# Two transformer layers on one core: first attention head's loads on two queues, norm by chunks, gates spread over the expert loop

## The chip, the cores and the metric

One core of one Trainium2 chip runs the whole program. The metric is the device time of one execution in microseconds (us). The engines are called PE (TensorE, matrix products, with its weight loads as PEld), DVE (VectorE), ACT (ScalarE), POOL (GpSimd) and SP (SyncE); a name with a q behind it (SPq, ACTq) is the engine's queue issuing a DMA. PSUM is the memory of 8 banks into which PE writes.

## What is computed

x has 2048 tokens of 128 features. Two layers follow each other, each with a mixing half and an expert half, and the result is added to x with a gate:

```
h = layernorm(x)*(1+ca)+sa ; x = x + ga*SSM(h)            # layer 0: conv, selective scan (16 states), gate
h = layernorm(x)*(1+cb)+sb ; x = x + gb*MoE0(h)           # 8 experts, top 2, at most 308 tokens each, silu
h = layernorm(x)*(1+ca)+sa ; x = x + ga*attention(h)      # layer 1: 16 heads of 8 features, rotary, softmax over 2048 keys
h = layernorm(x)*(1+cb)+sb ; x = x + gb*MoE1(h)           # 8 experts, top 2, no limit, gelu
```

sa, ca, ga, sb, cb, gb come from a small product of a condition vector ("modulation"), whose gates ga, gb are kept at 0.25 or more in size.

## The kernel before

Features lie on the 128 partitions, tokens along the free dimension, in NC=4 chunks of C=512 (or 16 tiles of 128). Each engine has a program of its own, written out by hand; semaphores order them (`pe.wait_ge(ln_sq_ready, n + 1)` waits until that count is reached). What stands behind a waiting instruction on its engine waits too.

**Norms.** `layer_norms` (PE L725, ACT L1118, DVE L1549) takes chunks through mean (PE L736), centre (DVE L1564), square (ACT L1125), var (PE L749, one column per tile), std (ACT L1134, Sqrt), rstd (DVE L1573), spread (PE L758), normed (DVE L1583), scaled (ACT L1142). `ln_steps` (L509) interleaves the parts: a part "behind" by 2 works on chunk s−2 in step s. LN0 and LN1 run as one stream, with the modulation (PE L716) behind the second mean; `busy` (L720) are filler products that no one reads, two ahead of each var in the later norms. LN3 comes after `combine` (DVE L1796: `total` L1802 per tile, `add` L1807 per chunk), for which PE turns the summed expert rows back (L1088).

**Scan inputs.** `ssm_inputs` (ACT L1146) applies Silu, Abs (L1158), copies (L1160), Exp (L1161) and Ln, and a table load of ScalarE stands ahead of the first use of a function after another.

**Experts.** `place` (DVE L1685) gives each of the 39 blocks of 128 rows its expert and its token rows: `lane_hot` (L1752) with PE's L1005, `passed`/`tile_expert` (L1753 to L1756), in layer 0 the gates (L1759 to L1761, `gate_wide`), then the rows (L1765 to L1768, `get_row`). POOL gathers a block's rows by indirect DMA (`get`, L1483) and later sends its results (`send`, L1490); SP loads the experts' weights (L685, L688). In layer 0 PE first spreads the gates (`spread_gates` L1009, 32 products into banks 0 to 3), ACT copies them (L1296), PE runs ten fillers, and then `sparse` (L1018) loops over the blocks: `turn` (L1027), `up` (L1037), `down` (L1049). Meanwhile DVE finds each expert's smallest kept gate by counting in rounds (`keep_capacity` L1816, `count_round` on PE L1052), until `gates_turned` and `pair_gates`.

**Attention.** The scores' shift is the exact row maximum, so each head h has a first pass of 64 "maxima" (PE L902, L903, L907: 128 queries by 512 keys; ACT L1249 copies one of two, DVE L1922 or L1926 reduces) and a second one of scores (L919), exponentials (ACT L1257) and values (L928) over 16 steps kt. The maxima of head h+1 run inside the steps of head h, LEAD=8 half steps ahead. Row maxima go from DVE (L1902) to POOL (`max_parts` L1456, L1458), are turned into rows by PE (`row` L909, L913) and ACT (L1241), and go by DMA into the query stack (`load_rows`, SP L624). `ROWS_AFTER = (6, 12)` says after which steps of head h the two rows of head h+1 are made. For head 0 everything of this comes first: SP stores q and k to DRAM (L606, L599), and q is loaded back in copies (`first_q` L547 by ACT, second half by SP; `load_k` L535 by SP). POOL makes the negative of q (L1439), copies values (L1446) and adds a bias to xT (L1471) ahead of its first row maxima. The maxima of head 0 use the banks of `FIRST_BANKS` and two places of `above_next`.

The order of SP around head 0 is:

```
store_q(0); load_k(0); store_q(1); store apart keys; first_q(1); load_q, load_k(1)
load_rows(0, half 0); load_q, load_k(2); load_rows(0, half 1); load_q, load_k(3)
```

## Time and profile before

| | |
|---|---|
| median of 3 runs | 1269.69 us (1266.83 to 1274.02) |
| the profiled execution | 1275.93 us, its span 1273.9 us |
| mean granted PE clock | 0.942 of full |
| busy share of the span | PE 88%, DVE 69%, ACT 63%, POOL 25% |
| chain that ended last | PE 63%, issue 10%, DVE 9%, ACT 7%, DMA 6%, POOL 3% |
| of it by line | L928 17%, L919 15%, L907 10%, L1257 5%, L1037 4%, L1049 4% |

The chain of waits is followed back from the last instruction to what released each. A timeline row has the start, the length, engine, line, operation, what is written and read, and in brackets how long the engine was idle before and what released it. Consecutive instructions of a kind are one row (x4).

### The profile page before, as it was taken

What the parts mean: (1) busy time and instruction counts of PE and PEld (TensorE: products, weight loads), DVE (VectorE), ACT (ScalarE), POOL (GpSimd) and SP (SyncE); (2) the same over time, 40 slices, a digit from 0 to 9 for tenths busy, and PEclk for the clock granted to TensorE, in tenths of its full rate; (3) what the DMA queues carried; (4) which work ended last, traced back from release to release, by engine and by line L of the source; (5) the groups of instructions that cost most, each with busy time, mean ns of one, the idle gap of its engine ahead of it and who ended that gap; (6) DMA issues with size and microseconds to landing.
All of it is one profiled execution on the core that took longest, in us unless ns stands there. A gap on an engine that the chain in (4) does not pass through costs nothing.

```text
span 1273.9 us, 21302 instructions
## 1 busy us (share of the span) xinstructions
PE 1125.3 (88%) x7754; PEld 549.1 (43%) x7758; DVE 875.9 (69%) x1621; ACT 808.0 (63%) x1197; POOL 312.8 (25%) x312
## 2 busy tenths in 40 slices
PE   7846779697986579999999999999999999988985
PEld 5512227497963123333333333333333332376875
DVE  2499984664038778888888888888888881253223
ACT  2653323174544458888888988888888889441222
POOL 0069850278725300000000000000000000005773
PEclk9969997798899779999999999999999999987998
DMA  2055510386641320011101111011110100006984
GB/s 100 1 173 188 206 52 31 127 270 212 193 157 59 113 65 11 26 36 36 36 8 30 36 35 36 6 31 36 36 34 4 32 4 3 3 34 221 292 259 134
DMA packets 50347, 107.16 MB, mean 84 GB/s; under 512 B 9796, under 2 KB 12132, under 8 KB 49860
## 3 DMA queue, kind: packets, MB, share of 16 engines
q1 hardware_dynamic: 44896, 94.61, 23.0%
q0 software_dynamic: 4992, 10.23, 2.8%
q8 instruction: 62, 1.02, 0.3%
q10 hardware_dynamic: 356, 0.97, 0.2%
q14 instruction: 41, 0.34, 0.1%
HBM read 92.41 MB, written 12.94 MB: 83 GB/s over the span
## 4 chain that ended last, share of the span: by engine, by line
PE 63%; issue 10%; DVE 9%; ACT 7%; DMA 6%; POOL 3%; SPq 1%; ACTq 0%; DVEq 0%; POOLq 0%
PE psum L928 17%; PE psum L919 15%; PE psum L907 10%; ACT probs L1257 5%; PE psum L1037 4%; PE psum L1049 4%; DMA x_got<-xtok_dram,get_row 3%; PE psum L758 2%; PE psum L736 2%; PE psum L1027 2%; DVE ssm_h L1647 1%; PE psum L749 1%; POOL y_dram L1490 1%; DMA y_in<-y_dram 1%; PE psum L723 1%
## 5 line engine op out<-in xcount | busy, mean ns | idle before, releaser
L1257 ACT ACTIVATE probs<-psum 128x1024 f32<-128x1024 f32 x512 | 496.2, 1023 | 53.9 <-PE psum L919 53.7
L1926 DVE TENSOR_REDUCE tile_max<-psum 128x1 f32<-128x512 f32 x720 | 466.4, 685 | 71.7 <-PE psum L907 66.0
L907 PE MATMUL psum<-k_stack,q_stack 64*128 64x512 bf16 x994 | 332.1, 387 | 18.8 <-DMA q_stack<-q_dram 15.6
L919 PE MATMUL psum<-q_stack,k_stack 64*128 64x512 bf16 x1024 | 284.1, 381 | 7.9 <-DMA q_stack<-shift_rows 4.1
L928 PE MATMUL psum<-probs,v_head 128*32 128x512 f32 x2048 | 272.8, 605 | 0.6 <-ACT probs L1257 0.6
L907 PEld LDWEIGHTS psum<-k_stack,q_stack 64*128 64x128 bf16 x994 | 89.8, 94 | 281.7 <-DVE tile_max L1926 123.7
L1456 POOL TENSOR_TENSOR max_parts<-row_max,no_shift 128x8 bf16<-128x8 f32 x32 | 6.4, 199 | 599.1 <-DVE row_max L1902 599.1
L919 PE MATMUL psum<-q_stack,k_ext 64*128 64x512 bf16 x512 | 144.6, 380 | 0.0
L919 PE MATMUL psum<-q_stack,ln_xc 64*128 64x512 bf16 x512 | 136.8, 376 | 0.0
L1249 ACT ACTIVATE ln_xn<-psum 128x512 f32<-128x512 f32 x150 | 89.3, 597 | 44.9 <-PE psum L907 16.4
L1483 POOL DMA_INDIRECT x_got<-xtok_dram,get_row x78 | 79.6, 1021 | 110.2 <-issue 60.8
L1922 DVE CUSTOM_DVE_ANT_0 proj_o<-psum,ln_xn 128x512 f32<-128x512 f32 x150 | 101.2, 682 | 3.0 <-issue 2.2
L919 PEld LDWEIGHTS psum<-q_stack,k_stack 64*128 64x128 bf16 x1024 | 70.1, 94 | 58.7 <-ACT probs L1257 34.4
L1490 POOL DMA_INDIRECT y_dram<-o_rows,put_row x78 | 81.1, 1039 | 35.2 <-ACT o_rows L1316 14.2
L1037 PE MATMUL psum<-x_cols,w1r 128*128 128x128 f32 x624 | 87.6, 287 | 0.2 <-ACT x_cols L1309 0.2
L1049 PE MATMUL psum<-w2r,hid 128*128 128x128 f32 x624 | 85.1, 281 | 1.9 <-ACT hid L1324 1.5
L1037 PEld LDWEIGHTS psum<-x_cols,w1r 128*128 128x128 f32 x624 | 81.2, 203 | 0.4 <-issue 0.4
L1405 POOL TENSOR_TENSOR h0T<-dtuT,ssm_b 128x1024 f32<-128x1024 f32 x32 | 76.9, 2415 | 17.6 <-DVE dtuT L1624 7.7
L1335 ACT ACTIVATE hid<-psum 128x512 f32<-128x512 f32 x39 | 23.3, 597 | 90.0 <-PE psum L1037 90.0
L1049 PEld LDWEIGHTS psum<-w2r,hid 128*128 128x128 f32 x624 | 78.6, 198 | 2.3 <-issue 2.2
L812 PE MATMUL psum<-ssm_g,mats 128*128 128x512 f32 x128 | 62.9, 616 | 11.5 <-POOL ssm_g L1379 6.4
L928 PEld LDWEIGHTS psum<-probs,v_head 128*32 128x32 f32 x2048 | 40.4, 108 | 70.1 <-issue 68.6
(273 smaller groups left out, 1268.4 us busy)
## 6 DMA issues: line engine op xcount, KB each, us to landing
w1r<-w SPq DMA_DIRECT2D x78, 256.0 KB, 3.8
w2r<-w SPq DMA_DIRECT2D x78, 256.0 KB, 3.6
ssm_b<-bc_dram SPq DMA_DIRECT2D x32, 512.0 KB, 3.7
k_stack<-k_dram SPq DMA_DIRECT2D x60, 120.0 KB
y_in<-y_dram SPq DMA_DIRECT2D x16, 256.0 KB, 4.7
q_stack<-q_dram SPq DMA_DIRECT2D x30, 96.0 KB
bc_p<-bc_dram SPq DMA_DIRECT2D x5, 512.0 KB, 5.2
k_stack<-k_dram SPq DMA_DIRECT2D x30, 80.0 KB
```

What stands on the lines that cost most here:

```text
L907: mm(bank, queries, k_stack[rows, u, keys:keys + C], start=True, stop=True).then_inc(s1_ps, 1)
L919: return mm(psum[:, 2 * slot + side, :], k[side_rows(side), kt * 128:(kt + 1) * 128], q_stack[side_rows(side), u, part, at:at + C], start= ...
L928: i = mm(psum[32 * j:32 * j + VM, 7, :], v_head[:, u, kt, :], probs[:, kt % 4, j * C:(j + 1) * C], start=kt == 0, stop=kt == KT - 1)
L1037: j = mm(psum[:, n % 3, hc * 128:(hc + 1) * 128], w1r[:, k, hc * 128:(hc + 1) * 128], x_cols[:, n % COL_RING, :], start=True, stop=True)
L1049: j = mm(psum[:, 6 + n % 2, 0:128], hid[:, n % 2, hc, :], w2r[:, k, hc, :], start=hc == 0, stop=hc == HC - 1)
L1249: f(above_next[:, n % 2, :], psum[:, bank_of(hs, p), :], ACT.Relu).then_inc(above_ready, 1)
L1257: f(probs[:, kt % 4, hf * HALF:(hf + 1) * HALF], banks(2 * slot, 2), ACT.Exp, scale=SCALE).then_inc(p_ready, 1)
L1405: g.tensor_tensor(ssm_dBu[:, n % 2, :], half(dtuT, hf), ssm_b[:, n % B_RING, :], ALU.mult).then_inc(dBu_ready, 1)
L1483: g.indirect_dma_start(x_got[:, k, :], None, xtok_dram, bass.IndirectOffsetOnAxis(get_row[:, i:i + 1], 0)).then_inc(got[k], 16)
L1490: g.indirect_dma_start(y_dram, bass.IndirectOffsetOnAxis(put_row[:, i:i + 1], 0), o_rows[:, k, :], None).then_inc(put[k], 16)
L1922: v.tensor_tensor_reduce(proj_o[:, r % 2, :], bank, above_next[:, r % 2, :], 1.0, LOWEST, ALU.add, ALU.max, top).then_inc(s1_read, 1)
L1926: v.tensor_reduce(top, bank, AX.X, ALU.max).then_inc(s1_read, 1)
```

## The change

1. Start: a zero tile `nothing`; PE runs 20 products on it before it waits for its parameters. Dummy activations (`table`) ask for ScalarE's tables early.
2. LN3: `turn_back` per chunk, DVE's `total` and `add` become parts of `ln_steps`; no fillers in that norm.
3. MoE 0: `spread_gates` moves into the loop, eight products behind each of the first four `down`, into bank 3; ACT copies a chunk after `columns(i+2)`; the count starts two rounds later.
4. `place`: the rows ahead of `passed`, `tile_expert` and the gates, in both layers. The fillers ahead of the wait for the rows (14 in layer 0, 10 in layer 1).
5. Head 0: six banks, three places, `store_q(0)` on ACT's queue, one side of `first_q(0)` on ACT and one on SP, `row(0,0)` in the middle of the maxima, the second row's load on ACT's queue. LEAD 4 half steps (eight maxima less ahead), rows after steps 8 and 14.

```diff
-FIRST_BANKS = (4, 5, 6, 1, 3)
-LEAD = 8
-ROWS_AFTER = (6, 12)
+FIRST_BANKS = (4, 5, 6, 1, 3, 7)
+LEAD = 4
+ROWS_AFTER = (8, 14)
+FIRST_ROW = SN // 2 + 12
+ABOVE = 3
...
-        above_next = ln_xn
+        above_next = [ln_xn[:, 0, :], ln_xn[:, 1, :], rope_sin[:, 0, :]]
...
 # SP, attention
-                store_q(0)
                 sp.wait_ge(k_stored, 32)
                 sp.wait_ge(stacks_clear, 3)
                 load_k(sp, 0, 0)
-                store_q(1)
+                sp.wait_ge(q_stored[0], 32)
+                first_q(sp, 0, (1,))
+                sp.wait_ge(first_q_in[0], 16 * FIRST_Q_LOADS)
+                store_q(sp, 1)
...
-                load_rows(0, 0, 0, 3)
+                load_rows(sp, 0, 0, 0, 3)
                 load_q(sp, 2, 2)
                 load_k(sp, 2, 2)
-                load_rows(0, 0, 1, 4)
 # PE, norms
-                    if first and not (routed is not None and c >= 2):
+                    if returned is None and first and not (routed is not None and c >= 2):
                         busy(psum[:, 4 + c, 128:C], 2)
...
+                if returned is not None:
+                    ln_steps(first, len(sources), (var, 3), (spread_rstd, 4), (back, 0), (mean, 1))
 # PE, attention
                 for p in range(SN):
...
+                    if p == FIRST_ROW:
+                        row(0, 0, 0, 0)
                     maxima(0, 0, p)
                 for p in range(RING):
                     maxima(1, 1, p)
-                pe.wait_ge(v_all_ready, TILES)
-                for hf in range(2):
-                    row(0, hf, hf, hf)
+                row(0, 1, 1, 1)
                 for p in range(RING, 2 * LEAD):
                     maxima(1, 1, p)
 # PE, experts
                 pe.wait_ge(tok_copied, NC * layer + NC)
+                busy(psum[:, 0, :], 10 if layer else 14)
                 pe.wait_ge(rows_ready, layer + 1)
-                if layer == 0:
-                    pe.wait_ge(gates_step, 1)
-                busy(psum[:, 0, :], 10)
                 turn(0)
...
                     down(i)
-                    if layer == 0 and i % 2 and i // 2 < ROUNDS:
-                        count_round(i // 2)
+                    if layer == 0 and i < NC:
+                        spread_gates(i)
+                    if layer == 0 and i % 2 and 0 <= i // 2 - COUNT_LATER < ROUNDS:
+                        count_round(i // 2 - COUNT_LATER)
 # PE, the program
+            pe.wait_ge(constants_ready, 1)
+            busy(psum[:, 6, :], 20, nothing)
             pe.wait_ge(params_in, 48)
             layer_norms(0, xT, h0T)
...
             place(0)
-            spread_gates()
             sparse(0)
-            layer_norms(3, xT)
+            layer_norms(3, xT, returned=0)
 # ACT
+            def table(kind):
+                k = next(asked)
+                f(table_out[:, k:k + 1], eps_col[:], kind)
...
                     f(chunk(uT, c), chunk(conv_y, c), ACT.Silu).then_inc(u_ready, 1)
+                table(ACT.Exp)
...
                     if m:
                         mid(m - 1)
+                    if m == NC + 3:
+                        store_q(act, 0)
...
+                table(ACT.Exp)
                 act.wait_ge(stacks_clear, 3)
                 act.wait_ge(q_stored[0], 32)
-                first_q(act, 0)
+                first_q(act, 0, (0,))
...
                 for p in range(SN):
+                    if p == FIRST_ROW:
+                        row(0, 0, 0, 0)
                     if FIRST_MAXIMA[p][3] == APART:
                         above(0, p)
                 above(1, 0)
-                for hf in range(2):
-                    row(0, hf, hf, hf)
-                above(1, GROUP)
+                row(0, 1, 1, 1)
+                load_rows(act, 0, 0, 1, 4)
...
                     if i + 2 < BLOCKS:
                         columns(i + 2)
+                    if 1 <= i <= NC:
+                        spread(i - 1)
 # DVE
+                ln_steps(first, len(sources), (total, 0), (add, 1), (normed, 5), (centre, 2), (rstd, 4))
...
             def keep_capacity():
-                dve.wait_ge(gates_step, 1)
+                dve.wait_ge(gates_step, NC)
```

The other `table` calls: Sqrt at the head of each `layer_norms`, Silu at that of `ssm_inputs`, Exp ahead of `route`'s Exp and Silu or Gelu behind it. `load_rows`, `store_q` and `first_q` are the same loads and stores as before with the issuing engine as an argument.

## Rows read from the trace of the kernel before

**Rows 1.** Windows: length, busy us (instructions) per engine, granted PE clock, DMA share, GB/s

```profile
45.00:52.00 7.00, 7.00 (x19) 3.64 (x18) 1.26 (x3) 5.16 (x8) 0.00 (x0) 0.76 0.00 1
...
505.00:545.00 40.00, 39.82 (x326) 12.59 (x324) 35.58 (x67) 35.69 (x44) 1.06 (x5) 1.00 0.10 29
1071.80:1080.10 8.30, 8.16 (x70) 1.54 (x64) 0.00 (x0) 7.70 (x9) 0.00 (x0) 1.00 0.01 2
```

**Rows 2.** Timeline of the start: start us, length us, engine, line, operation

```profile
8.47 3.75 PE L736 MATMUL psum<-xT,mats 128*128 128x512 f32 x4 [8.47 <-DMA xT<-xT_in]
...
12.01 5.12 PE L716 MATMUL psum<-silu_c,wmod 128*128 128x1 f32 x24
...
25.67 1.71 PE L749 MATMUL psum<-mats,ln_sq 128*128 128x1 f32 x8
...
36.73 0.95 PE L749 MATMUL psum<-mats,ln_sq 128*128 128x1 f32 x8
...
39.62 0.95 PE L749 MATMUL psum<-mats,ln_sq 128*128 128x1 f32 x8
```

**Rows 3.** Timeline, start of MoE 0

```profile
234.51 0.48 DVE L1753 TENSOR_TENSOR passed<-tiles_run,place_c 128x312 f32<-128x312 f32 x1
...
235.63 0.28 DVE L1759 TENSOR_TENSOR rt_eq<-masks 128x128 f32<-128x128 f32 x1
...
237.42 0.19 DVE L1765 SCALAR_TENSOR_TENSOR vacant<-psum,place_c 128x39 f32<-128x39 f32 x1
...
237.56 6.55 PE L1014 MATMUL psum<-mats,ln_xc 128*128 128x128 f32 x32 [2.61 <-DVE ln_xc L1761]
...
246.16 3.96 PE L723 MATMUL psum<-ident_b 128*128 128x512 bf16 x10 [2.06 <-ACT h0T L1296]
```

**Rows 4.** Timeline, the scan's inputs on ScalarE

```profile
64.12 1.28 ACT L1161 ACT_TABLE_LOAD   x1
```

**Rows 5.** One line: sends of MoE 0, 256 to 267 us

```profile
L1490 POOL DMA_INDIRECT y_dram<-o_rows,put_row x5: 987/987/999, 256.4 to 266.6; - x5
```

**Rows 6.** One line of code: w1 products of MoE 0's last blocks

```profile
L1037 PE MATMUL psum<-x_cols,w1r x32: 274/275/276, 345.4 to 352.0; 128*128 128x128 f32 x32
```

**Rows 7.** DMA issues at 238 to 242 us: count, median us to landing

```profile
x_got<-xtok_dram,get_row POOLq DMA_INDIRECT x2, 5.0
```

**Rows 8.** Timeline of the third norm

```profile
365.25 2.59 ACT L1342 ACTIVATE y_sum<-y_in,pair_gate 128x128 f32<-128x128 f32 x8 [0.64 <-DMA y_in<-y_dram]
...
381.54 1.16 PE L758 MATMUL psum<-mats,ln_rstd 128*128 128x128 f32 x8 [0.87 <-DVE ln_rstd L1573]
```

**Rows 9.** Timeline, head 0

```profile
415.87 1.22 ACTq L553 DMA_DIRECT2D q_stack<-q_dram  x1
...
419.76 0.58 ACTq L555 DMA_DIRECT2D q_stack<-q_dram  x1
...
424.93 1.04 PE L907 MATMUL psum<-k_stack,q_stack 64*128 64x512 bf16 x4 [15.64 <-DMA q_stack<-q_dram]
...
432.61 5.45 POOL L1471 TENSOR_SCALAR xT<-xT,gated_bo 128x2048 f32<-128x2048 f32 x1
...
450.84 0.22 PE L913 MATMUL psum<-ident_b,max_parts 128*16 128x128 bf16 x1
...
465.05 0.61 PE L919 MATMUL psum<-q_stack,k_stack 64*128 64x512 bf16 x2 [4.14 <-DMA q_stack<-shift_rows]
```

**Rows 10.** One line: first products of apart maxima, 434 to 449 us

```profile
L902 PE MATMUL psum<-k_stack,q_stack x20: 373/387/388, 434.4 to 448.1; 64*128 64x512 bf16 x20
```

**Rows 11.** Timeline, the second row load of a steady head

```profile
536.81 0.22 PE L913 MATMUL psum<-ident_b,max_parts 128*16 128x128 bf16 x1
...
537.53 1.26 SPq L624 DMA_DIRECT2D q_stack<-shift_rows  x2
...
540.49 0.59 PE L919 MATMUL psum<-q_stack,k_stack 64*128 64x512 bf16 x2
```

**Rows 12.** Chain of waits through head 0: start us, us, what

```profile
462.49 2.51 DMA q_stack<-shift_rows
```

More of the change, by code:

```diff
@@ L11 @@
 from contextlib import ExitStack
+import itertools
 import numpy as np
@@ L509, in ln_steps @@
         def ln_steps(first, count, *parts):
-            for s in range(NC * first, NC * (first + count) + 3):
+            for s in range(NC * first, NC * (first + count) + 6):
                 for part, behind in parts:
@@ L1050, in down, with spread_gates @@
                     j.then_inc(rows_ps, 1)
+                def spread_gates(c):
+                    if c == 0:
+                        pe.wait_ge(wide_ready, 1)
+                    else:
+                        pe.wait_ge(gates_step, c)
+                    for t in range(TPC * c, TPC * (c + 1)):
+                        j = mm(psum[:, 3, t % TPC * 128:(t % TPC + 1) * 128], ln_xc[:, t * 128:(t + 1) * 128], mat("ident"),
+                               start=True, stop=True)
+                    j.then_inc(gates_ps, 1)
                 def count_round(rnd):
@@ L1142, in scaled @@
                     f(chunk(dst, c), ln_xn[:, c % 2, :], ACT.Identity, scale=scale, bias=bias).then_inc(ready, 1)
+                if first == 0:
+                    act.wait_ge(constants_ready, 2)
+                table(ACT.Sqrt)
                 ln_steps(first, len(results), (square, 1), (std, 2), (scaled, 3))
             def ssm_inputs():
+                table(ACT.Silu)
                 for c in range(NC):
@@ L1196, in route @@
             def route(layer):
+                table(ACT.Exp)
                 act.wait_ge(shifted_ready, layer + 1)
                 f(rt["prob"][:], rt["logit"][:], ACT.Exp).then_inc(exp_ready, 1)
+                table((ACT.Silu, ACT.Gelu)[layer])
             def attention_inputs():
@@ L1350, in _ @@
             place(0)
-            spread_gates()
             silu_blocks()
@@ L1587, in layer_norms, with total, add @@
                     residual(1)
-                ln_steps(first, len(sources), (normed, 3), (centre, 0), (rstd, 2))
+                if combined is None:
+                    ln_steps(first, len(sources), (normed, 3), (centre, 0), (rstd, 2))
+                    return
+                def total(n):
+                    total_rows(combined, n - NC * first)
+                def add(n):
+                    add_rows(combined, n - NC * first)
+                ln_steps(first, len(sources), (total, 0), (add, 1), (normed, 5), (centre, 2), (rstd, 4))
             def ssm_inputs():
@@ L1752, in place @@
                     v.tensor_scalar(lane_hot[:, q, :], lanes[:], lane_f[:, q:q + 1], None, ALU.is_equal).then_inc(place_ready, 1)
+                dve.wait_ge(count_ps, 3 * layer + 3)
+                row, tile = (psum[:, 7, n * BLOCKS:(n + 1) * BLOCKS] for n in range(2))
+                step(v.scalar_tensor_tensor(vacant[:], row, 0.0, placing("spare"), ALU.is_equal, ALU.mult))
+                step(v.scalar_tensor_tensor(row_f[:], row, -float(TILES), vacant[:], ALU.add, ALU.add))
+                step(v.tensor_tensor(put_row[:], row_f[:], tile, ALU.add))
+                v.tensor_scalar(get_row[:], put_row[:], L - 1, None, ALU.bitwise_and).then_inc(rows_ready, 1)
                 step(v.tensor_tensor(passed[:], tiles_run[:].unsqueeze(1).to_broadcast([128, BLOCKS, NE]),
```

120 lines of the change are left out of this document (57 added, 63 removed).

## The prediction, made before the changed kernel had run

> **What bounds the kernel now.** First the page's chain of waits (its shares stand in the table above): TensorE (PE) carries 63% of it, three attention lines (L907, L919, L928) two thirds of that. Then the table of windows, for where there is room [rows 1]: in a steady head PE is busy 39.82 of 40.00 us at a full clock, so no change of waits can win anything there. Room lies only where stages meet. So I read the timelines of the five places that the diff touches and looked in each for the wait that ends last: the start, the scan's inputs, the two expert stages, the third norm, and head 0.
>
> **The start.** PE has nothing before xT lands at 8.47; two means then take 3.75 and the modulation's 24 one-column products 5.12 [rows 2]. Durations tell the clock's level: the eight variance products take 1.71 at 25.67 and 0.95 at 39.62, so the start runs at the half level (1.2 GHz), the later part at the full one. The change puts 20 matmuls of 512 columns into the empty 8 us. Ten such take 3.96 in a stretch of mixed level [rows 3], so 20 take some 8 and end about when xT lands. If they raise the clock, the means take half (−1.9), the modulation 5.12×0.95/1.71 = 2.85 (−2.3), var(0) a little less: −4.6 in all. The three further steps at the half level would gain too if the clock held: a full-level step is 39.62 − 36.73 = 2.89, a half-level one 2.89×1.71/0.95 = 5.2, so 3×2.3. But [rows 1] show a granted clock of 0.76 from 45 to 52, right behind a stretch in which PE did little but one-column products, and the modulation is such a stretch; I take it that the clock falls there. **−4.6** (0, never raised, to −11, held throughout). The Trainium skill (TensorE: Matmul & The Clock Gate, Part 1) says that the throttled state is the default and that activity releases it. By that the means at least run at the full level, which is the same −4.6.
>
> The dummy activations move table loads of 1.28 to places where ScalarE idles. One of them costs: the Exp load of 64.12 [rows 4] moves in front of the copies that wait for uT's products and delays those by up to 1.28; expA gets it back at 64.12, but the DVE chain between only in part: **+0.9** (0 to +1.5). The others (Sqrt in the norms, Exp and Gelu in route) lie beside longer work of PE or DVE before and after: 0; without that cover 1.28 each.
>
> **MoE 0.** DVE does passed to gate_wide from 234.51 on, and the place rows only from 237.42; the first gather waits for them [rows 3]. Behind stand spread_gates (6.55 on PE, from 237.56), ScalarE's copy, ten fillers (3.96 at 246.16), then turn, up, hidden, down; the first result leaves at 256.4. From there POOL is the bound: five sends from 256.4 to 266.6, 2.55 a block [rows 5]. PE alone needs less: 32 products, four blocks, start between 345.4 and 352.0, so (6.6 − 7×0.14)/3 = 1.9 a block where no gathers are left [rows 6].
> With the rows first (0.9 of steps from about 235.0) the first gather is issued at 236.9; it lands 5.0 to 5.4 later [rows 7], so at 242.3, the second at 244.4. The fillers run ahead of that wait instead of behind it, and the 6.5 from turn(0), 249.9 today, to the first send stay: first send at about 249, 7.4 earlier. The gates come back inside the loop: 6.55/4 = 1.6 in each of blocks 0 to 3, which then run at PE's 1.9+1.6 = 3.5 and not at POOL's 2.55. The fifth send comes at 249+4×3.5 = 263.0 against 266.6: −3.6, and I take off 0.3 for the clock: **−3.3** (−1 to −7.4, all of the shift of the first send). The w1 and w2 loads start 1.4 later, now behind the rows; the first use is later still: 0. The counting starts two blocks later and waits for nothing that POOL waits for: 0.
> In MoE 1 there are no gates; the rows stand behind tile_expert's three steps alone, 235.63 − 234.51 = 1.1 by layer 0's rows: **−1.1** (0 to −2).
>
> **The third norm.** Now each chunk is turned back, added and normed as it comes. But the chunks come from DRAM one by one: ScalarE's last weighing ends at 367.84, and total, back, add, mean, centre, square, var, std, rstd, spread of the last chunk stay in series behind it. Chained with this stage's durations the last spread starts at 381.45; it starts at 381.54 today [rows 8]. So the gain is 0: what the order frees was not what ended last. The fillers go, so the clock may fall ahead of the projections: the spread's 1.16 becomes about 2, the projections lose about 1: **+2** (−2 to +4).
>
> **Head 0** [rows 9]. ScalarE issues the first q loads from 415.87 to 420.34, six in a row, SP being busy with k's loads behind its store of q; PE waits 15.64 and starts at 424.93. After the change ScalarE stores q, SP loads k meanwhile, and each issues three of the six: the last issue ends at about 418.1. The second store of q, which today runs at the same time, now waits for them to land. So the maxima start about 4 earlier.
> Then four maxima take (448.1 − 434.4)/9 = 1.52 [rows 10] (20 products, two for each four): a circle PE, ScalarE, DVE, with DVE busy 2×0.61. A third place and a sixth bank take the circle's gaps away: 1.28. But q's second half goes out behind the first's landing, as late as now (its negative ready at about 432.5), and row(0,0), moved to place 44 of 64, waits for max_parts, which POOL makes behind xT's add, 432.61+5.45 and some steps: 439.4 at the earliest. PE comes there at about 437 and waits 2.4. The last 20 maxima follow in 20/4×1.28 = 6.4; all are done at about 447, where row(0,0) starts at 450.84 today: −4.
> Behind that today: two rows, 16 maxima of head 1, scores(0,0), and scores(0,1) only at 465.05, since SP loads head 2's q and k between the two row loads: 14.2 from the last maximum on. After it the first row is long loaded, ScalarE itself issues the second's load, and eight maxima run beside it: copy, issue and landing take 4.9. That is −9.3, with the other **−13** (−9, a second stall, to −17, none). The eight maxima that no longer run ahead run in two more steps of head 14, which take 8.30/4 = 2.08 today [rows 1] and about 2.4 then: **+0.7**.
> The Trainium skill (DMA: Bandwidth & Descriptors, rules for kernel authors) holds that spreading DMAs over issuing engines brings no bandwidth and saves only the sequencer's issue time. By that alone the sum would be 2 smaller; it is rival (b).
>
> **Sum.** −4.6+0.9−3.3−1.1+2−13+0.7 = −18.4. From the profiled execution's 1275.9 this makes 1257.5; that execution lies 6.2 over the median of the runs, so on the median it is 1269.7−18.4 = **1251**.
>
> **Rivals.** (a) The clock holds through the modulation: 6.5 more, 1245. For it: a full run of matmuls stands right ahead. Against: the 0.76 [rows 1]. (b) The second queue saves only issue time, 420.34 − 418.1 = 2.2 instead of 4: 1253. For it: the same transfers on the same engines; against: the second store of q is out of their way. (c) The gates in the loop give back all of MoE 0's gain, from 4.4 of PE per block on (249+4×4.4 = 266.6): 1254.5. For it: PE at a lower clock; against: 1.9+1.6. (d) No stall at place 44, if POOL's add starts as much earlier as the rest: 1248. Against: it stands behind q's second half. (e) **Slower:** the second row of each next head follows step 14 and no longer 12. In [rows 11] the row at 536.81 is followed, up to the scores at 540.49, by the pieces that then stand before its first use: 3.68. SP issues its load from 537.53, the second half of it at 538.16; with head 0's 2.51 from there [rows 12] it lands at 540.67, 0.2 late, 15×0.2 = 3 in all. From 1.2 late in each of 15 heads on it eats the 18.4; at 2 late it gives 1281. Against: the 2.51 is from a time when k's loads run beside it. (f) Head 0's end does not move, as POOL's chain and the clock there set it; the other terms alone stay: 1269.7−4.6+0.9−3.3−1.1+2 = 1263.6.
>
> **Numbers.** Forecast 0.53, (a) 0.12, (b) 0.10, (c) 0.08, (d) 0.08, (e) 0.04, (f) 0.05. The terms' bounds are independent of each other; the root of the sum of their squares is about 8, and a median of three runs moves by some 3 more. That gives 1240 to 1262, with (a) to (d) inside and a little added below for (a): 1239 to 1262. A measurement can tell 0.5% from no change, 6.3 us: 1263.3 to 1276.0 is "same". (a) to (d) and nearly all of the forecast lie below it, (f) and the forecast's tail in it, most of (e) above: 0.88, 0.08, 0.04.
>
> **What would show it.** First variance product near 14 instead of 17. In MoE 0 the first send near 249, the fifth near 263. The third norm's last spread, less the shift ahead of it, within 2 of 381.5. From ScalarE's first q load to the first maximum 5 to 6 instead of 9; four maxima in 1.28; one wait of PE on POOL ahead of row(0,0); the last first maximum to scores(0,1) in 5. Steady heads at 39.8 of 40. A wait for shift_rows ahead of every head's second scores would prove the forecast wrong and (e) right, and so would a longer stage that I call unchanged.

## The result, and the profile after

The changed kernel takes 1254.28 us (median of 10 executions, 1248.23 to 1259.69) against 1272.38 (10, 1266.56 to 1278.94) for the kernel before on the same chip: a ratio of 0.986 [0.983, 0.9885], 18.1 us less. The profiled execution took 1257.04, 18.9 less than that of before, with a span of 1255.2 and a mean granted clock of 0.937. The forecast of 1251 is 3.3 under this median. Of that, 2.7 is the kernel before: its median over these ten executions lies that much above the one of three from which the forecast was counted.

That the sum agrees says little about its terms, so each stage is measured by itself: as the time between the starts of two named instructions, one at each end of it (for a product of PE, the start of the load of its weights). The stages follow each other, so the differences of one pair of profiles add up to the whole. Such a table needs more than one profile of each kernel, as will be seen. The column of all profiles has the difference of the means over all the profiles, those of the experiments below included, in which the stage is as before or as the change has it, and in brackets how many there are of each; where no bracket stands, it has the range of all.

```
stage                                   before    after   this   all profiles    forecast
                                                          pair   (how many)
start to LN1's first w1 product          45.85    38.32   -7.5   -2.8 (2, 10)    -4.6
w1 to the first scan                     32.73    32.95   +0.2   +0.4            +0.9
w2 to the logits (LN2, table loads only) 28.13    24.62   -3.5   22.9 to 28.1     0
first lane_hot to the tenth send         50.15    46.06   -4.1   -5.4 (2, 11)    -3.3
tenth to 39th send                       75.80    74.34   -1.5   72.8 to 76.9     0
39th send to the first q/k product       28.20    32.62   +4.4   +0.7 (2, 8)    +2
q/k projections to the store of q        28.57    30.37   +1.8   28.5 to 30.4     0
store of q to head 0's output copy       95.50    85.29  -10.2  -10.1 (2, 6)    -13
output copies of heads 0 to 14          558.64   559.35   +0.7   +0.7            +0.7
wo to the routing (LN4, table loads only) 30.32    33.36   +3.0   28.5 to 33.4     0
routing to MoE 1's first send            28.03    26.67   -1.4   -1.4 (2, 12)    -1.1
```

What is left (to the last instruction) is −0.7, and the pair's sum −18.7, as the spans have it. Two stages in which the change moves nothing but table loads moved by −3.5 and +3.0 in this pair, and one that it does reorder by +4.4. A single pair of profiles would have misled on all three.

**The chain of waits** of the changed kernel's profile, by engine and by line:

```profile
PE 61%; issue 11%; DVE 8%; ACT 7%; POOL 6%; DMA 6%; SPq 1%; ACTq 0%; DVEq 0%; POOLq 0%
```

POOL's share doubled, from 3% to 6%; one new piece of it is an addition of 5.45 in head 0, below, and 2% each of the chain are the gathers and the sends of the expert blocks.

**The start.** The timeline of the changed kernel, PE, against [rows 2]:

```profile
0.98 6.18 PE L730 MATMUL psum<-nothing 128*128 128x512 bf16 x20 [0.98 <-DVE x1pad L1558]
8.88 1.96 PE L743 MATMUL psum<-xT,mats 128*128 128x512 f32 x4 [1.72 <-DMA xT<-xT_in]
10.67 2.73 PE L723 MATMUL psum<-silu_c,wmod 128*128 128x1 f32 x24
13.27 1.03 PE L756 MATMUL psum<-mats,ln_sq 128*128 128x1 f32 x8
...
15.51 1.71 PE L756 MATMUL psum<-mats,ln_sq 128*128 128x1 f32 x8
...
20.63 1.37 PE L756 MATMUL psum<-mats,ln_sq 128*128 128x1 f32 x8
```

The reader is to see the level in equal groups of instructions: the eight variance products take 1.03, then 1.71, then 1.37 and later 0.95. So PE runs at the full level (2.4 GHz) through the means (1.96 instead of 3.75) and the modulation (2.73 instead of 5.12), and falls to the half level (1.2 GHz) right behind it, as forecast. How long it stays there differs. In this profile the granted clock is 0.50 from 14.8 to 21.4 us; in that of the kernel with the shortest median below it is 0.50 from 13.3 to 26.6, and there the first w1 product starts at 41.36 instead of 38.32.

**MoE 0.** Timeline of its start, then the line of the sends:

```profile
223.97 4.33 PE L730 MATMUL psum<-ident_b 128*128 128x512 bf16 x14
...
224.88 0.18 DVE L1803 TENSOR_SCALAR get_row<-put_row 128x39 int32<-128x39 int32 x1
...
225.93 1.16 POOL L1518 DMA_INDIRECT x_got<-xtok_dram,get_row  x1 [40.11 <-DVE get_row L1803]
...
229.00 0.46 PE L1035 MATMUL psum<-mats,x_got 128*128 128x128 f32 x2 [0.70 <-DMA x_got<-xtok_dram,get_row]
...
232.21 0.49 PE L1035 MATMUL psum<-mats,x_got 128*128 128x128 f32 x2 [2.75 <-DMA x_got<-xtok_dram,get_row]
...
238.54 1.74 PE L1066 MATMUL psum<-mats,ln_xc 128*128 128x128 f32 x8
...
242.12 1.06 PE L1066 MATMUL psum<-mats,ln_xc 128*128 128x128 f32 x8
```

```profile
L1525 POOL DMA_INDIRECT y_dram<-o_rows,put_row x5: 985/986/997, 239.3 to 251.7; - x5
```

The first gather waits for the rows alone, the fillers end before it lands, and the gates' products stand between blocks. With this stage 10.8 earlier than before (221.11 less 210.32, the routing), the forecast's first and fifth send of 249 and 263.0 are 238.2 and 252.2; they came at 239.3 and 251.7 [rows 5].

**The third norm**, timeline: the last spread and the first projection, against [rows 8]:

```profile
368.66 2.07 PE L765 MATMUL psum<-mats,ln_rstd 128*128 128x128 f32 x8 [0.87 <-DVE ln_rstd L1608]
...
371.52 3.78 PE L867 MATMUL psum<-normT,mats 128*128 128x512 f32 x4 [0.78 <-DVE ln_xn L1618]
```

A spread of 2.07 and four projections in 3.78 are the half level; the next profile of the same kernel shows 1.16 and 1.98 in their place.

**Head 0**, timeline, against [rows 9]: queues, PE and POOL.

```profile
399.47 2.23 SPq L551 DMA_DIRECT2D k_stack<-k_dram  x3
...
401.88 1.31 ACTq L565 DMA_DIRECT2D q_dram<-q_parts  x2
...
407.78 0.62 SPq L573 DMA_DIRECT2D q_stack<-q_dram  x1
407.84 1.40 ACTq L573 DMA_DIRECT2D q_stack<-q_dram  x1
...
410.35 0.32 ACTq L575 DMA_DIRECT2D q_stack<-q_dram  x1
...
413.12 1.24 SPq L565 DMA_DIRECT2D q_dram<-q_parts  x2
...
413.24 1.04 PE L918 MATMUL psum<-k_stack,q_stack 64*128 64x512 bf16 x4 [14.10 <-DMA q_stack<-q_dram]
...
424.58 5.45 POOL L1506 TENSOR_SCALAR xT<-xT,gated_bo 128x2048 f32<-128x2048 f32 x1
...
430.53 0.22 PE L924 MATMUL psum<-ident_b,max_parts 128*16 128x128 bf16 x1 [2.73 <-POOL max_parts L1493]
...
439.26 0.22 PE L924 MATMUL psum<-ident_b,max_parts 128*16 128x128 bf16 x1 [1.00 <-POOL max_parts L1493]
...
439.81 1.39 ACTq L558 DMA_DIRECT2D q_stack<-shift_rows  x2
...
444.68 0.61 PE L930 MATMUL psum<-q_stack,k_stack 64*128 64x512 bf16 x2 [1.02 <-DMA q_stack<-shift_rows]
```

The two stores of q in the kernel before:

```profile
412.04 1.19 SPq L606 DMA_DIRECT2D q_dram<-q_parts  x2
...
418.81 1.24 SPq L606 DMA_DIRECT2D q_dram<-q_parts  x2
```

Five things are to be seen. The loads of q are issued in 2.9 (407.78 to 410.67) instead of 4.5. But they begin 5.9 behind the store of q (401.88), where they began 3.8 behind it (412.04 to 415.87); as they wait for the store, this is also the time in which it lands. The second store of q, which SP now issues only when the first loads have landed, comes 11.2 behind the first (413.12), where it came 6.8 behind it (418.81). PE waits 2.73 for POOL ahead of row(0,0), whose row maxima stand behind the 5.45 of the addition. And the scores of the second half start 5.4 behind row(0,1), waiting for its load, where they started 13.2 behind it (451.84 to 465.05).

**A steady head** in the table of windows shows the same 39.8 of 40 as [rows 1]:

```profile
500.00:540.00 40.00, 39.83 (x326) 12.54 (x323) 35.59 (x67) 35.69 (x45) 1.07 (x5) 1.00 0.10 29
```

### The profile page after: what moved, and what is told of

The parts are those of the page before. It is cut to its first block, busy times and chain, and to the rows that moved or that the text cites. A ratio compares the mean times of both kernels' runs of the same rounds, so it can differ in the third digit from the quotient of the medians.

```text
span 1255.2 us, 21344 instructions
## 1 busy us (share of the span) xinstructions
PE 1120.8 (89%) x7770; PEld 546.1 (44%) x7774; DVE 874.4 (70%) x1621; ACT 808.3 (64%) x1211; POOL 313.6 (25%) x312
## 4 chain that ended last, share of the span: by engine, by line
PE 61%; issue 11%; DVE 8%; ACT 7%; POOL 6%; DMA 6%; SPq 1%; ACTq 0%; DVEq 0%; POOLq 0%
PE psum L939 17%; PE psum L930 16%; PE psum L918 10%; ACT probs L1290 5%; PE psum L1045 4%; PE psum L1057 4%; DMA x_got<-xtok_dram,get_row 3%; PE psum L765 2%; POOL y_dram L1525 2%; POOL x_got L1518 2%; DVE ssm_h L1692 1%; PE psum L743 1%; PE psum L1035 1%; PE psum L756 1%; DMA y_in<-y_dram 1%
## 5 line engine op out<-in xcount | busy, mean ns | idle before, releaser
L1282 ACT ACTIVATE ln_xn<-psum 128x512 f32<-128x512 f32 x100 | 59.2, 597 | 25.4 <-PE psum L914 11.7
L1966 DVE CUSTOM_DVE_ANT_0 proj_o<-psum,ln_xn 128x512 f32<-128x512 f32 x100 | 67.7, 683 | 2.9 <-PE psum L918 2.7
```

What stands on the lines that cost most here:

```text
L1966: v.tensor_tensor_reduce(proj_o[:, r % 2, :], bank, above_next[r % ABOVE], 1.0, LOWEST, ALU.add, ALU.max, top).then_inc(s1_read, 1)
```

## The experiments

All edits are against the changed kernel and leave nothing of the computation out. Kernels within a group ran on one chip. Medians of different groups cannot be laid side by side to a few us: that of the kernel before was 1277.32, 1272.74 and 1268.27 in the three groups. The changed kernel itself was not in the first two, so there what a part is worth is read from its stage.

### First group: one part undone at a time

**Without the products of the start.**

```diff
             pe.wait_ge(constants_ready, 1)
-            busy(psum[:, 6, :], 20, nothing)
             pe.wait_ge(params_in, 48)
```

> The changed kernel without the 20 products on the zero tile. My theory: those products raise PE's clock ahead of the first mean and bring forward the whole first norm, so without them the first variance product starts near 16.9 us instead of 13.3, the first w1 projection at 45 to 46 us instead of 38.4, and the total is 6 to 9 us longer: ratio to the kernel before 0.991 to 0.993 instead of 0.986. Rival: the earlier start of the projections in the changed kernel is an accident of when the clock rose in that execution; then the first var still moves, by 3.6 us, but the projections start no more than 4 us later and the ratio is 0.988 to 0.989.

1256.06, ratio 0.9833 [0.981, 0.9856]. Timeline of its start, PE:

```profile
9.24 3.43 PE L743 MATMUL psum<-xT,mats 128*128 128x512 f32 x4 [9.24 <-DMA xT<-xT_in]
12.50 2.74 PE L723 MATMUL psum<-silu_c,wmod 128*128 128x1 f32 x24
15.10 1.38 PE L756 MATMUL psum<-mats,ln_sq 128*128 128x1 f32 x8
...
18.18 1.71 PE L756 MATMUL psum<-mats,ln_sq 128*128 128x1 f32 x8
```

Without the products the means run at the half level, but the clock has risen by their end: the modulation takes 2.74 and not the 5.12 of [rows 2]. The first variance product starts at 15.10 instead of 13.27, the first w1 product at 43.48; with the products it starts at 38.2 to 42.4 in ten profiles. The ratio lies under those of the theory and of the rival, but the median is 3.8 to 4.0 over those of two kernels of this group that keep the products (1252.11 and 1252.22, below). So the 2.3 that the forecast took for the modulation is mostly not the products' doing; what they give for certain is the means (−1.5) and some of var(0).

**The third norm as before.**

```diff
-                if layer == 1:
-                    for c in range(NC):
-                        turn_back(layer, c)
+                for c in range(NC):
+                    turn_back(layer, c)
...
-            layer_norms(3, xT, returned=0)
+            layer_norms(3, xT)
...
-            layer_norms(3, xT, combined=0)
+            combine(0)
+            layer_norms(3, xT)
```

> The changed kernel with the third norm as before: all chunks combined first, then the norm with its fillers. My theory: the norm by chunks loses, since the fillers that held the clock are gone and the parts of a chunk wait for each other in order; the stretch from the first weighing to the first of the q and k projections takes 22.0 us as in the kernel before instead of 26.2, the clock stays at the full level in it, and the total is 4 to 6 us shorter: ratio 0.981 to 0.983. Rival: the loss in the changed kernel's profile was an accident of the clock; then the stretch with the old order also varies and the ratio stays within 0.002 of 0.986.

1252.11, ratio 0.9795 [0.977, 0.9819]. From the 39th send to the first projection 30.88; in the other kernels of this group, which keep the norm by chunks, 28.44, 27.73 and 28.30. From the first profile of the changed kernel (32.62) I had formed the theory that the norm by chunks loses 4 to 6. It falls, but the 30.88 is not the old order's either: the granted clock was 0.50 from 356 to 361 us in this execution, while its chunks were being turned back, and the kernel before, with the same order, takes 28.20 and 28.56. So both theories of a loss rest on the clock of one execution. At an equal clock the two orders are compared with the third group.

**Head 0 as before** (banks, places, lead, rows, queues).

```diff
-FIRST_BANKS = (4, 5, 6, 1, 3, 7)
-LEAD = 4
-ROWS_AFTER = (8, 14)
+FIRST_BANKS = (4, 5, 6, 1, 3)
+LEAD = 8
+ROWS_AFTER = (6, 12)
...
-ABOVE = 3
+ABOVE = 2
...
+                store_q(sp, 0)
...
                 load_k(sp, 0, 0)
-                sp.wait_ge(q_stored[0], 32)
-                first_q(sp, 0, (1,))
-                sp.wait_ge(first_q_in[0], 16 * FIRST_Q_LOADS)
                 store_q(sp, 1)
...
+                load_rows(sp, 0, 0, 1, 4)
...
-                first_q(act, 0, (0,))
+                first_q(act, 0)
...
-                row(0, 1, 1, 1)
+                for hf in range(2):
+                    row(0, hf, hf, hf)
```

> The changed kernel with head 0 as before (five banks, two places, store and loads of q as before, rows behind the maxima, LEAD 8, rows after steps 6 and 12). My theory: head 0 is worth about 10 us less 0.7 at the end, so the ratio is 0.993 to 0.995, and 14 us lie between the end of the last first maximum and the second scores, as before. Rival: the part is worth the 13 us of my prediction, and what was missing in the profile is lost to contention elsewhere: ratio 0.996 or more.

1259.42, ratio 0.987 [0.9841, 0.9899], the longest of the group by 3.4 to 7.3. Its stage from the store of q to the output copy takes 97.4, as in the kernel before (95.5 and 97.1), against 86.5, 85.2 and 87.4 in the other three: 11 us by the stage, less the 0.7 of the later heads. The ratio lies under both that were expected. The store of q, here on SP and ahead of the loads of k, has landed 4.2 behind its issue, and 5.7, 5.8 and 6.5 behind it there.

**The gates ahead of the loop**, rows still first.

```diff
-COUNT_LATER = 2
+COUNT_LATER = 0
...
-                busy(psum[:, 0, :], 10 if layer else 14)
                 pe.wait_ge(rows_ready, layer + 1)
+                if layer == 0:
+                    pe.wait_ge(gates_step, NC)
+                busy(psum[:, 0, :], 10)
...
-                    if layer == 0 and i < NC:
-                        spread_gates(i)
...
             place(0)
+            for c in range(NC):
+                spread_gates(c)
             sparse(0)
```

> The changed kernel with the gates spread ahead of the expert loop of layer 0 in one piece (banks 0 to 3, four copies), the ten fillers behind that and the count as early as before; the token rows still come first. My theory: the first send comes 6 to 8 us later than in the changed kernel, counted from the ready rows, but the blocks 0 to 3 run at the pace of GpSimd, so that the tenth block is only 2 to 4 us later: ratio 0.988 to 0.989. Rival: the gates in the loop give everything back, and the kernel is as fast as the changed one: ratio 0.985 to 0.987.

1252.22, ratio 0.9799 [0.9774, 0.9824]. The first send comes 16.2 behind the first gather instead of 11.4 to 13.5, so 2.7 to 4.8 later and not 6 to 8, but the next four come in 10.3 instead of 11.4 to 12.4; first gather to tenth send 39.4, against 37.4 in the mean of the eleven profiles with the gates in the loop (35.7 to 38.6). So of this stage's 5.4 the rows first give about 3.5 and the gates in the loop about 2, by this one profile; the median shows no loss against the others of the group.

### Second group: what stands on head 0's path

**The kernel before once more**, one execution.

> The kernel before, unchanged, for a second profile of it: how much do the stages that the change does not touch vary from one execution to the next? My theory: the first norm, the norm ahead of MoE 0 and the one ahead of MoE 1 vary by 2 to 4 us each with the moment at which PE's clock falls or rises, and the w2 projection to the logits takes 23.7 to 26 us here, not 28.1 as in the profile shown. Rival: those 28.1 us belong to the kernel before (its Sqrt table load stands in the norm), and it takes 27.5 or more again.

1270.53. Timeline of its start:

```profile
8.75 3.60 PE L736 MATMUL psum<-xT,mats 128*128 128x512 f32 x4 [8.75 <-DMA xT<-xT_in]
12.19 2.74 PE L716 MATMUL psum<-silu_c,wmod 128*128 128x1 f32 x24
14.79 1.22 PE L749 MATMUL psum<-mats,ln_sq 128*128 128x1 f32 x8
```

Here the clock rose during the means also without any filler, and the first w1 product starts at 40.74 instead of 45.85: the profile on which the forecast rests shows the longer of the two starts, and the longest of all the profiles here. All the other stages agree with those of the first profile to within 2, but LN2 takes 23.88 instead of 28.13.

**POOL's addition behind head 0's own work.**

```diff
-                g.tensor_scalar(xT[:], xT[:], gated_bo[:], None, ALU.add).then_inc(x_biased, 1)
                 for h in range(NH):
                     head(h, h % UN, more=h + 2 < NH)
+                    if h == 0:
+                        g.tensor_scalar(xT[:], xT[:], gated_bo[:], None, ALU.add).then_inc(x_biased, 1)
```

> The changed kernel with GpSimd's bias add on xT (5.45 us) moved behind the row maxima of head 0. My theory: PE's wait of 2.7 us for max_parts ahead of row(0,0) goes, and the first maxima end 2 to 3 us earlier; the total falls by as much, ratio 0.977 to 0.979 where the changed kernel would have 0.980 here. Rival: another wait takes its place (the second half of q, or the copy of row(0,0) in front of ScalarE's next copies), and the first maxima end less than 1 us earlier.

1250.94, ratio 0.9827 [0.9789, 0.9865]. Timeline, row(0,0) in its place in the maxima:

```profile
428.46 0.21 POOL L1493 TENSOR_TENSOR max_parts<-row_max,max_parts 128x8 bf16<-128x8 f32 x1
430.51 0.22 PE L924 MATMUL psum<-ident_b,max_parts 128*16 128x128 bf16 x1
```

The wait is gone, POOL is done 1.8 ahead. First maximum to row(0,1) takes 23.4 instead of 26.4; about 0.5 of the 3.0 comes back behind row(0,1) (48.7 and 49.2 to the output copy, against 48.4 in the mean of the six profiles that have head 0 as the change has it). So about 2.5 is left. The total does not show that: the ratio is above the 0.977 to 0.979 expected, and this group has no median of the changed kernel.

**The same, with the fillers back in the third norm.**

```diff
-                    if returned is None and first and not (routed is not None and c >= 2):
+                    if first and not (routed is not None and c >= 2):
```

> The kernel of the run before this one with the fillers back in the third norm by chunks (two products ahead of each variance). My theory after four executions of the norm by chunks (15.1 us from the last chunk's weighing to the q and k projections in three, 19.8 in one with the clock at half level): the fillers cost nothing and keep the clock, 15 to 15.5 us. Rival: the fillers stand in PE's order ahead of products that are ready, and it takes 16 us or more.

1247.22, ratio 0.98 [0.9759, 0.9841]. The stage itself did not get shorter in its profile (29.55, with 29.20 in the one without fillers), so the 3.7 between the two medians is not explained by it. The six executions of each overlap (1242.26 to 1251.18 and 1245.79 to 1257.06), and that the fillers gain anything is not shown.

**The loads of k behind those of q.**

```diff
-                load_k(sp, 0, 0)
                 sp.wait_ge(q_stored[0], 32)
                 first_q(sp, 0, (1,))
+                load_k(sp, 0, 0)
                 sp.wait_ge(first_q_in[0], 16 * FIRST_Q_LOADS)
```

> The changed kernel with the k loads of head 0 behind the first q loads, so that the store of q's first half has the DMA engines to itself. My theory: the store lands 5.7 to 6.5 us after its issue in the changed kernel, against 3.8 in the kernel before, since k's loads run beside it on the same 16 DMA engines; here it lands after 3.7 to 4.3 us. The first maxima then wait for k and start later all the same. Rival: ScalarE's queue makes the store slower, and it takes 5.7 us or more here too.

1247.67, one execution. Timeline of the queues:

```profile
395.77 1.31 ACTq L565 DMA_DIRECT2D q_dram<-q_parts  x2
399.91 0.75 SPq L573 DMA_DIRECT2D q_stack<-q_dram  x1
399.92 1.45 ACTq L573 DMA_DIRECT2D q_stack<-q_dram  x1
...
401.96 2.05 SPq L551 DMA_DIRECT2D k_stack<-k_dram  x3
...
409.03 1.03 PE L918 MATMUL psum<-k_stack,q_stack 64*128 64x512 bf16 x4 [15.98 <-DMA k_ext<-k_dram]
```

With no k load beside it the same store, still on ScalarE's queue, lands in 4.14. But the loads of q now have k's beside them: from their last issue to POOL's first use of q it takes 3.7 (402.80 to 406.55) instead of 2.5 (410.67 to 413.18), k is late, and the first maximum comes 13.3 behind the store. Yet row(0,0) comes 28.9 behind it, where it comes 28.8 behind it in the mean of the six profiles, and PE waits 1.33 for POOL there instead of 2.73: in these profiles it is POOL's addition that sets the row, and maxima that start earlier only wait longer.

### Third group: the rest of head 0, and the margin

**The changed kernel again.**

> The changed kernel, unchanged, on the chip of the three runs behind it and with a second profile: the ratio lies within 0.981 to 0.988 again. In the profile the third norm takes 15.1 to 15.6 us from the last chunk's weighing to the projections (not 19.8) if that was an accident of the clock; it takes over 17 again if the norm by chunks itself costs that.

1251.73 (1248.21 to 1257.32), ratio 0.986 [0.9811, 0.991]. Timeline of the third norm's end:

```profile
350.82 2.57 ACT L1378 ACTIVATE y_sum<-y_in,pair_gate 128x128 f32<-128x128 f32 x8 [1.03 <-DMA y_in<-y_dram]
...
366.19 1.16 PE L765 MATMUL psum<-mats,ln_rstd 128*128 128x128 f32 x8 [0.87 <-DVE ln_rstd L1608]
...
368.13 1.98 PE L867 MATMUL psum<-normT,mats 128*128 128x512 f32 x4 [0.78 <-DVE ln_xn L1618]
```

The stage takes 28.27 and not 32.62, its last products at the full level: the +4.4 of the first profile is that execution's clock, not the norm's order. At the full level the order can be weighed: from the end of ScalarE's last weighing (353.39) to the first projection it takes 14.74 here, 14.74 or 14.75 in four more profiles by chunks, and 15.64 and 15.66 in the two of the kernel before. With the fillers back it takes 14.99 in three profiles. The granted clock of this stretch is 0.99 to 1.00 in all of these; in the other four profiles it is 0.69 to 0.94, and the stretch takes 15.2 to 19.4. So the order by chunks gives 0.9, and its two fillers for each chunk cost about 0.25.

**The second row's load alone on the engines**: with the two edits of the kernel with fillers, and

```diff
                 load_rows(sp, 0, 0, 0, 3)
+                sp.wait_ge(rows_in[1], ROW_LOADS)
                 load_q(sp, 2, 2)
                 load_k(sp, 2, 2)
```

> The changed kernel with three edits: the bias add behind head 0's row maxima, fillers in the third norm by chunks, and SyncE waiting for the second row load of head 0 before it loads q and k of heads 2 and 3. My theory: that row load lands 4.0 us after its issue in the kernel without the last edit because the loads for heads 2 and 3 run beside it; now it lands 2.0 to 2.8 us after, PE's wait of 1.3 us ahead of the second scores goes, and the total is 3.5 to 5 us under the changed kernel's in this call. Rival: the eight maxima of head 1 end no earlier than that, so the second scores start at most 0.3 us earlier, and nothing is won against the kernel with two edits.

1245.14 (1243.72 to 1249.0), ratio 0.9805 [0.9757, 0.9853]: the shortest median of all, 6.6 under the changed kernel in the same group, where 3.5 to 5 was expected for the three edits together. Timeline without this wait, then with it:

```profile
432.03 1.39 ACTq L558 DMA_DIRECT2D q_stack<-shift_rows  x2
...
437.41 0.61 PE L930 MATMUL psum<-q_stack,k_stack 64*128 64x512 bf16 x2 [1.31 <-DMA q_stack<-shift_rows]
```

```profile
433.56 1.39 ACTq L558 DMA_DIRECT2D q_stack<-shift_rows  x2
...
437.08 0.98 PE L931 MATMUL psum<-q_stack,k_stack 64*128 64x512 bf16 x2
```

Issue to the second half's scores 5.4, then 3.5 with no wait. From row(0,1) to the output copy it takes 48.7, then 46.2 (and 46.2 again in the next kernel, which keeps this edit).

**This kernel without the products of the start.**

```diff
-            busy(psum[:, 6, :], 20, nothing)
```

> The kernel of the run before this one without the 20 products at the start. My theory: in its profile the first variance product comes 1.9 to 3.7 us later, and its median is 2 to 5 us over that of the kernel before it in this call, as the first run without them (0.9833 against 0.9797 for its neighbours) suggests. Rival: the clock rises a little later but then holds as long, and nothing over 1 us is left at the first projection.

1250.58 (1246.47 to 1253.57), ratio 0.9841 [0.9792, 0.9891]: 5.4 more than with them. In the two profiles the first variance product is 1.8 later and the whole span 3.4 longer, 1.5 of it up to the first w1 product and 0.9 in LN2.

**The second row one step later.**

```diff
-ROWS_AFTER = (8, 14)
+ROWS_AFTER = (8, 15)
```

> The changed kernel with the second row of the next head after step 15 instead of 14: one step of about 2.4 us less between the row and its first use. My theory: after step 14 the row's load (3.0 to 3.2 us from PE's row to its landing) fits before the first use 3.7 us later by some 0.5 us, so one step later PE waits 1.7 to 2.0 us at the start of each of 15 heads: 25 to 30 us more, ratio 1.000 to 1.008. Rival: the maxima that run ahead and the queue of exponentials cover such a wait, and the total grows by less than 10 us.

1285.23 (1276.7 to 1298.31), ratio 1.0107 [1.0068, 1.0147]: 33.5 over the changed kernel. Windows of a steady head, then the timeline of one row's load:

```profile
500.00:540.00 40.00, 38.34 (x313) 11.93 (x308) 33.85 (x64) 34.39 (x42) 1.06 (x5) 1.00 0.10 29
```

```profile
519.50 0.22 PE L924 MATMUL psum<-ident_b,max_parts 128*16 128x128 bf16 x1
...
520.08 1.26 SPq L558 DMA_DIRECT2D q_stack<-shift_rows  x2
...
522.43 0.39 PE L930 MATMUL psum<-q_stack,k_stack 64*128 64x512 bf16 x2 [1.54 <-DMA q_stack<-shift_rows]
```

The output copies of heads 0 to 14 are 33.8 further apart, 2.4 a head. The load is issued 0.58 after its row, no later than in [rows 11] (0.72), but PE has only 1.4 of work between the row and the row's first use, and then waits 1.54. Of the 2.4, PE idles 1.5; in the rest its products run longer, with a granted clock of 0.98 over these heads instead of 1.00.

## Why the prediction was right in the sum and where its steps missed

**Start, −4.6 forecast, −2.8 measured.** The products do raise the clock, and it falls behind the modulation as forecast; rival (a) is out (1.71 at 15.51). The reason that the forecast gave for the fall is not in its row, though: ahead of the 0.76 at 45 us [rows 1], PE ran one group of one-column products (0.95 at 41.64) among three spreads of 128 columns (from 40.65, 42.67 and 44.70), not a stretch of them. Mis-sized is the term for the modulation, −2.3: it was taken as slow before, by [rows 2], but in the second profile of before and in both kernels without the products it already takes 2.74. And −2.8 is a difference of starts that vary by 4 to 5 in either kernel. In the one direct comparison of medians the products are worth 5.4; of the 3.4 between the two profiles the start has 1.5 and LN2 0.9, the rest I cannot place. The rule of the Trainium skill (TensorE: Matmul & The Clock Gate, Part 1), that activity releases the throttled state, is borne out by the means: 1.96 behind the products, 3.43 to 3.75 without.

**Scan inputs.** +0.9 forecast, +0.4 measured: inside its bounds.

**MoE 0, −3.3 forecast, −5.4 measured.** The first gather comes 2.4 earlier behind the first lane_hot, as forecast. Mis-sized is the pace of the blocks with gates, "3.5": the five sends took 11.4 to 12.4, so 2.9 to 3.1 a block. The products of the gates take 1.06 at the full level (242.12 above) and not the quarter of 6.55 that [rows 3] show, part of which ran at the lower level, as the first of the four does here (1.74). Rival (c), that the gates give everything back, is out: the stage keeps 5.4, and with the gates ahead of the loop it is some 2 longer.

**MoE 1** −1.4 for −1.1.

**The third norm, +2 forecast, +0.7 measured**, and +0.6 in the projections behind it, where the forecast has a part of its +2 (29.1 in the mean of the eight profiles by chunks without fillers, 28.6 before). That the chain of the last chunk stays was right, but not that the order gains 0: at the full level it gives 0.9. The other step that missed is "the clock may fall ahead of the projections": it did in the shown execution, where the first projection comes 19.4 behind the last weighing instead of 14.74, but in five of the eight the stage from the last weighing on is not touched by it. So the sign named for this stage, the last spread within 2 of 381.5 less the shift ahead of it, failed in the first profile (368.66 for 365.2) and held in the second (366.19 for 366.1).

**Head 0, −13 forecast, −10.1 measured.** Three of its steps missed.

The first is "The maxima start about 4 earlier". They start 1.6 earlier behind the store of q, in the mean of the six profiles against the two of before, and three things add up to that. The store takes 2.0 longer to land (5.9 instead of 3.8), for which the forecast had nothing; the loads are issued in 2.9 instead of 4.4; and from their last issue to the first maximum it takes 2.6 instead of 4.7. ScalarE's store runs beside SP's loads of k, which before could only be issued after it; it is landed after 5.4 to 6.5 instead of 3.8, and after 4.14 with the k loads out of the way. The gain behind the last issue is what the forecast holds against rival (b): the second store of q, issued among the loads before (418.81), is out of their way. No run tests that by itself. So rival (b), a gain of issue time and nothing else, is near in size (2.2) but is not what happened. The Trainium skill (DMA: Bandwidth & Descriptors, Rules for kernel authors) states that spreading DMAs over the issuing engines does not help bandwidth and saves only the sequencer's issue time. This trace agrees: the second queue itself saved 1.5 of issue, and the store paid 1.6 to 2.7 for its company.

The second is "q's second half goes out behind the first's landing, as late as now". It goes out later, 11.2 behind the first store instead of 6.8, and so POOL's addition starts 22.8 behind that store instead of 21.0. This is the step that cost time: PE's stall on POOL at row(0,0) came as forecast (2.4, measured 2.73), it hangs on the addition, and moving the addition takes it away. Rival (d) is out. The stall also makes the start of the maxima free, which the forecast did not see: from the store to row(0,1) the change gives 2.2, not 4. Four maxima take 1.28, as forecast (every second product of L913 starts at 417.33, 418.59, 419.88 and 421.16); but the last 20 are "done at about 447" in the forecast, 7.6 behind its 439.4, where its own pace gives 6.4. In the profile it is 7.9 from row(0,0) to the last row maximum (438.46).

The third is "copy, issue and landing take 4.9". From the last row maximum to the scores of the second half it takes 6.2 (438.46 to 444.68) instead of 14.0 (451.04 to 465.05), so −7.8 and not −9.3; up to the output copy the change gives 8.0 behind row(0,1) (56.4 to 48.4). The 4.9 had the load alone, but SP was loading q and k for later heads, and PE waited 1.0 for it. With those loads held back it is 4.9 (432.16 to 437.08), the wait is gone, and 2.5 us with it. Rival (f) is out.

**The end.** +0.7, as forecast. **Rival (e)**, the second row too late, did not come in at step 14, where a steady head stays at 39.83 of 40; one step later it does and costs more than the whole change brings. So its mechanism was right, and the margin is less than one step.

So the sum, −18.4 forecast and −18.1 by the medians, came out within 1 us partly by luck: head 0 (2.9 short) and the start (1.8 short) were made up by MoE 0 (2.1), the third norm with its projections (0.7) and smaller terms (0.8). By the means of the stages alone it is −17.3.

**What stays open**: why the clock falls in one execution of a stage and not in the next; whether the fillers in the third norm prevent that, for their 0.25 (by chunks with them, the clock stays up behind the last weighing in three profiles of three, and without them in five of eight, and in the other three the projections up to the store of q take 1.0 to 1.8 more than 28.6; but it also fell in the one with the old order and fillers), and whether anything of the 3.7 between the two medians of the second group is theirs; why the loads of q land sooner behind their last issue; and where the rest of the products' 5.4 lies.

## What to carry to other kernels

Take the time between two named instructions as the unit of comparison, and more than one profile, before you put a difference of a few us down to an edit. When a transfer on the path is moved to a second queue, look at what the first queue now starts earlier: it will run beside the very transfer that was to be sped up. Holding it back gave 2.5 us in one place here (loads for later heads) and nothing in another (k, which the same head needs). A stall behind an engine that is busy with something not yet needed is cured by the order on that engine; here, until it was, an earlier start of the work ahead of it was worth nothing.

## Of the hardware, not expected

A store of q that lands 3.8 to 4.2 us after its issue took 5.4 to 6.5 with loads of k issued 2.4 us ahead of it on another queue. A small row load was used 5.4 us after its issue beside loads of q and k for other heads, and 3.5 us after it, with no wait, alone.

Stages with the same products differ by 4 to 5 us between executions with the moment at which PE's clock falls or rises: LN2 took 22.9 to 28.1, LN4 28.5 to 33.4, the start of the changed kernel and its variants with the products 38.2 to 42.4. In the third norm the two levels stand side by side: the same spread 1.16 or 2.07, the same four projections 1.98 or 3.78. In the changed kernel's profile the granted clock falls to 0.50 at 14.8 us right behind a stretch in which PE was busy throughout (12.0 to 14.7), at first with the one-column products of the modulation.
